# Two chained cross-attention layers on one core: row groups of 51 and 26 in place of 45 and 32, the first unit's order on TensorE and ScalarE, and where SyncE issues the x loads

## The chip, the cores and the metric

The kernel runs on one core of one Trainium2 chip. The metric is the time of one execution on the device in microseconds (us). A profile of one execution gives the time line of each engine; the time of an instruction in it is counted from the first instruction of the program. Granted clock is the share of full speed (2.4 GHz) that TensorE was given.

## What is computed

Two cross-attention layers follow each other. Queries are x (2 batches of 2048 rows, 512 channels); keys and values of both layers come from a context of 77 rows for each batch.

```python
# layer 0: one head of 512 channels, with a mask; residual
q = x @ Wq.T + bq; k = y @ Wk.T + bk; v = y @ Wv.T + bv
scores = where(mask == 0, NEG, q @ k.T)
x = softmax(scores) @ v + x
# layer 1: 16 heads of 32 channels, scaled by 1/sqrt(32); output projection, residual, layer norm
Q, K, V = ...                        # 16 heads each
context = softmax(Q @ K.T / sqrt(32)) @ V
x = context @ W_o.T + b_o + x
out = (x - mean) / sqrt(var + 1e-5) * gamma + beta
```

## The kernel before

The 4096 query rows are cut into 8 blocks of 512. A block has 4 units, one for each group of 4 heads (g = 0 to 3), so there are 32 units, and the Python loop over k writes a step for each: step k does the scores of unit k, the transposes and the context product of unit k-1, the query product of unit k+1, and a share of the output projection of the block before. Every engine has its own instruction list, written out by hand in this order; nothing is reordered by a scheduler, and semaphores tie the lists together. The weights of layer 0 are folded in the prologue: `a0`, `c0` give its scores straight from x, `u` carries its values through layer 1's query weights, `v0` through the output projection.

Precision is kept by splitting numbers into a high part (`x_h`, `wq_h`) and a rest (`x_l`, `wq_l`), both in fp32r. For the layer-0 probabilities a product of 77 rows needs three terms, high by high, high by rest, rest by high. They are packed into two matmuls: `p0_a` holds the 77 high rows and below them the first `TAIL` rows again, `p0_b` the 77 rest rows and below them the last `REST` of the high rows; `u_a`, `u_b`, `v0_a`, `v0_b` are packed to match. The rows below row 77 are copied on chip by DMAs: `stack_weights` and `stack_probs`, called here stack moves. Query matmuls 12 and 13 of a block's first unit wait for the stack moves of the block's `p0` (semaphore `p0_stacked`).

In layer 1 the four heads' probabilities of a unit (4 times 77 columns of `prob`) are transposed on TensorE in three chunks (`CHUNK`, L1063), which ScalarE copies to `pt` (L574). A head that lies across two chunks is put together in `pt_1` by two DMAs, `gather(i, k, 0)` and `gather(i, k, 1)` (L334, L336), called gathers 0 and 1 here; the context product (L1099) waits for both. Before, gather 0 and the first stack move copy 45 rows of 2 KB, gather 1 and the second stack move 32.

SyncE (SP) issues nearly all DMAs, strictly in its order. In a step with g = 3 that is: gather 0, the two stack moves, gather 1, the two halves of the next x (`next_x`, 512 KB each), the mask (`next_mask`), then a store. `next_x(i, b, first, last)` waits until GpSimd (POOL) has made the rests `x_l` of the chunks that it overwrites:

```python
wait(sp, xl_ready, CH * blocks(i, b) + last)
wait(sp, l0_done, blocks(i, b + 1))
```

Step 0 on TensorE (PE) is: scores of unit 0, all 14 query matmuls of unit 1, the rest of the projection of v1T, `layer0` of block 1 (its layer-0 scores), the transposes of v1 (`to_rows`). On ScalarE (ACT) it is: the 16 exps of unit 0, `round_q` of unit 1 (the copy of ps_q to q), four v1T copies, four roundings of wo (`wo_h`), two v1 copies. `scores` of a unit waits for `round_q` of it.

Of the kernel before, what the change touches and what calls it, by code (L numbers as in the profile page):

```python
# [25 lines left out]

REST = HEAD_DIM
TAIL = KEYS - REST  # L30
AROWS = KEYS + TAIL
BROWS = KEYS + REST
QUERY = OUTPUT = 3 * CH + 2
NEG = -1000000000.0
LN_EPS = 1e-05
# [8 lines left out]

CHUNKS = 3
SHIFT = HEAD_DIM
SPLIT = KEYS - SHIFT
SHIFTED = SHIFT + KEYS  # L50
CHUNK = ((0, KEYS + SPLIT), (KEYS + SPLIT, 3 * KEYS), (3 * KEYS, GCOLS))
LAST = BLOCKS - 1


def xattn_kernel(nc, xT, x, mask, ctxT, w0k, w0q, w0v, w1q, w1k, w1v, w1o, cols, rows, out):
# [7 lines left out]
    with ExitStack() as ctx:  # L63
        def sb(name, shape, dt=F32, stack=ctx):
            return stack.enter_context(nc.sbuf_tensor(name, shape, dt))
# [33 lines left out]
        wo_l = sb("wo_l", [P, CH, DIM], F32R)  # L99
        a0 = sb("a0", [P, CH, BATCH * KEYS])  # L100
        c0 = sb("c0", [P, BATCH * KEYS])
        u_a = sb("u_a", [AROWS, BATCH, DIM], F32R)
        u_b = sb("u_b", [BROWS, BATCH, DIM], F32R)
        v0_a = sb("v0_a", [AROWS, BATCH, DIM], F32R)
        v0_b = sb("v0_b", [BROWS, BATCH, DIM], F32R)
        k1T = sb("k1T", [P, CH, BATCH * KEYS])
        v1 = sb("v1", [KEYS, BATCH, DIM])
# [13 lines left out]
        n0 = sb("n0", [P, TILES, KEYS])  # L121
        m0 = sb("m0", [P, TILES, KEYS])
        stat0 = sb("stat0", [P, 3, TILES])
        p0_a = sb("p0_a", [AROWS, 2, BLOCK], F32R)
        p0_b = sb("p0_b", [BROWS, 2, BLOCK], F32R)
        q = sb("q", [P, 2, BLOCK])
        mx = sb("mx", [P, 2, GROUP_HEADS, TILES])
# [113 lines left out]
        def _(sp):  # L241
# [53 lines left out]
            def move(to, frm, done):  # L295

                sp.dma_start(f32(to), f32(frm)).then_inc(done, 16)

            def stack_weights(a, b, own, done, remaining, count):

                sp.wait_ge(remaining, count)
                move(a[KEYS:AROWS, own], rest[0:TAIL, own], done)
                move(b[KEYS:BROWS, own], rest[TAIL:KEYS, own], done)

            def stack_probs(i, b):

                if not block_exists(i, b):
                    return
                wait(sp, p0h_ready, blocks(i, b) + 1)
                move(p0_a[KEYS:AROWS, b % 2], p0_a[0:TAIL, b % 2], p0_stacked)  # L310
                move(p0_b[KEYS:BROWS, b % 2], p0_a[TAIL:KEYS, b % 2], p0_stacked)

            stack_weights(u_a, u_b, slice(0, 1), u_stacked[0], u_ready, 1)
            sp.wait_ge(p0_stacked, 32)
            next_x(0, 0, 0, 2)
            next_x(0, 0, 2, CH)
            next_mask(0, 0)
# [10 lines left out]
            def gather(i, k, c):  # L328

                if not unit_exists(i, k) or k == UNITS - 1:  # L330
                    return
                wait(sp, pt_ready, chunks(i, k, c) + 1)
                if c == 0:
                    sp.dma_start(pt_1[0:SPLIT], pt[KEYS:KEYS + SPLIT, 0]).then_inc(pt_moved, 16)  # L334
                else:
                    sp.dma_start(pt_1[SPLIT:KEYS], pt[0:SHIFT, 1]).then_inc(pt_moved, 16)  # L336

            def step(i, k):
                g, b = k % CH, k // CH
                gather(i, k - 1, 0)  # L340
                if g == 3:
                    stack_probs(i, b + 1)
                gather(i, k - 1, 1)
                if k == 1:
                    stack_weights(u_a, u_b, slice(1, 2), u_stacked[1], u_ready, 2)
                if k == 3:
                    sp.wait_ge(mm_u, BATCH)
                    sp.wait_ge(wq_ready, 2)
                    sp.wait_ge(wq_l_ready, 2)
                    load_rows(i, 0, 0)  # L350
                if g == 3:
                    next_x(i, b + 1, 0, 2)
                    next_x(i, b + 1, 2, CH)
                    next_mask(i, b + 1)
                    store(i, b - 1, 0)
                if k == 4:
                    for t in range(1, TILES):
                        load_rows(i, 0, t)
                if g == 3 and b == LAST - 1:
                    sp.wait_ge(xl_ready, CH * BLOCKS)  # L360
                    sp.wait_ge(xh_ready, CH * BLOCKS)
                    last_x = x[LAST % 2, TILES * (LAST // 2):TILES * (LAST // 2 + 1)]
                    sp.dma_start(last_y[:], last_x.rearrange("t p d -> p t d")).then_inc(ld_last, 16)
# [126 lines left out]
        def _(act):  # L490
# [53 lines left out]
            round_wq(0, 2)  # L544
            leave(bank[3:5], mm_v0T, v0T, cols_sb[:, 2], v0T_ready, first=0, last=2)
            exp0(0, 0)
            leave(bank[3:5], mm_v0T, v0T, cols_sb[:, 2], v0T_ready, first=2, last=CH)
            round_wq(2, CH)
            round_u(0)
            round_p0(0, 0)  # L550
            act.wait_ge(p0h_ready, 1)
            act.dma_start(f32(p0_a[KEYS:AROWS, 0]), f32(p0_a[0:TAIL, 0])).then_inc(p0_stacked, 16)
            act.dma_start(f32(p0_b[KEYS:BROWS, 0]), f32(p0_a[TAIL:KEYS, 0])).then_inc(p0_stacked, 16)
            act.wait_ge(bk1_ready, 1)
            leave(bank[1:3], mm_k1T, k1T, bk1_scaled, k1T_ready, scale=SCALE)
# [47 lines left out]
            def step(i, k):  # L603
                g, b = k % CH, k // CH
                if k <= UNITS:
                    round_ct(i, k - 2)
                transposed(i, k - 1, 0)
                exps(i, k, 0)
                if g == 3:
                    round_p0(i, b + 1)  # L610
                transposed(i, k - 1, 1)
                exps(i, k, 1)
                transposed(i, k - 1, 2)
                exps(i, k, 2)
# [12 lines left out]
                if type(i) is int and k == 1:
                    round_u(1)
                round_q(i, k + 1)
                if k == 0:  # L630
                    leave(bank[5:7], mm_v1T, v1T, cols_sb[:, 5], v1T_ready)
                    act.wait_ge(ld_w1o, 16)
                    for c in range(CH):
                        nc.scalar.activation(wo_h[:, c], raw3[:, c], ACT.Copy).then_inc(wo_h_ready, 1)
                    for v in range(BATCH):
                        act.wait_ge(mm_v1, v + 1)
                        nc.scalar.activation(v1[:, v], bank[5 + v][0:KEYS, :], ACT.Copy).then_inc(v1_ready, 1)
# [316 lines left out]
        def _(pe):  # L954
# [258 lines left out]
            def step(i, k):  # L1213
# [11 lines left out]
                if type(i) is int and k == CH + 1:  # L1225
                    pe.wait_ge(v0_stacked, 32)
                    pe.wait_ge(v0_copied, BATCH)
                    pe.wait_ge(wo_ready, CH)
                scores(i, k)
                if type(i) is int and k == 1:  # L1230
                    pe.wait_ge(v1_ready, BATCH)
                transposes(i, k - 1, 0)
# [22 lines left out]
                    fold(1, 2, CH)  # L1255
                if g == 0:
                    part(2)
                    if k == 0:
                        project(bank[5:7], raw1, ctxT_sb, mm_v1T, [ld_w1v, ld_w1v], 1, CH)
                    layer0(i, b + 1)  # L1260
                    if k == 0:
                        pe.wait_ge(v1T_ready, CH)
                        for v in range(BATCH):
                            to_rows(bank[5 + v], v1T, v, mm_v1)
# [46 lines left out]
```

## Time and profile before

| | us |
|---|---|
| median of 3 runs | 394.94 |
| the three runs | 394.95, 392.46, 394.94 |
| the profiled execution, its own time | 394.95 |
| its span, first to last instruction | 393.0 |
| mean granted clock | 0.993 |

The profiled execution's own time is 1.95 us over its span; that part lies outside of the instructions. Busy shares of the span: TensorE 96%, its weight loads 73%, VectorE 75%, ScalarE 63%, GpSimd 56%. A matmul's end in the profile is modelled, so its time on the path is read from the distance between starts.

### The profile page before, as it was taken

To read this page: it belongs to the slowest core of one execution; us is meant where nothing else is said; L and a number is where in the kernel's file an instruction comes from. 1 tells how busy PE (TensorE), PEld (TensorE's weight loads), DVE (VectorE), ACT (ScalarE), POOL (GpSimd) and SP (SyncE) were. 2 spreads that over 40 slices of the span, in tenths; PEclk is the share of its full clock that TensorE was granted. 3 is DMA by queue.
4 is the path that set the end of the run, shared out by engine and by line. 5 is a ranking of instruction groups with operands and counts; after the bars stand their busy time and mean duration, and the time that the engine had idled before them with its cause. 6 is when DMAs were issued, how large, how long until landed. Compare 5 with 4: busy or idle time off the path is not lost.

```text
span 393.0 us, 11993 instructions
## 1 busy us (share of the span) xinstructions
PE 377.4 (96%) x4860; PEld 286.7 (73%) x4860; DVE 295.1 (75%) x711; ACT 245.9 (63%) x749; POOL 222.0 (56%) x245
## 2 busy tenths in 40 slices
PE   8999998899999999999999999999999999799894
PEld 7878956577777787777777777778777777577663
DVE  0446587568867997799977996799778997457886
ACT  2343778765588666866487558856686648556820
POOL 0520655435647764785578664785478647733541
PEclk9999999999999999999999999999999999899999
DMA  8937410530042322522152224222243113322022
GB/s 309 392 125 231 123 39 20 189 107 4 18 157 98 98 71 65 176 94 64 44 177 77 85 72 155 99 98 72 83 147 118 30 57 92 138 97 71 19 107 107
DMA packets 22461, 42.52 MB, mean 108 GB/s; under 512 B 3685, under 2 KB 5221, under 8 KB 22279
## 3 DMA queue, kind: packets, MB, share of 16 engines
q1 hardware_dynamic: 21866, 41.06, 31.8%
q8 instruction: 39, 0.64, 0.7%
q10 hardware_dynamic: 540, 0.69, 0.5%
q14 instruction: 16, 0.12, 0.1%
HBM read 26.49 MB, written 8.39 MB: 89 GB/s over the span
## 4 chain that ended last, share of the span: by engine, by line
PE 82%; ACT 9%; DMA 4%; DVE 3%; issue 1%; SPq 0%; DVEq 0%
PE ps_q L1035 21%; PE ps_out L1124 21%; PE ps_t L1063 11%; PE ps_s L1049 7%; PE ps_pv L1099 6%; PE ps_out L995 5%; ACT prob L563 3%; ACT y L600 2%; PE ps_s L961 2%; DMA pt<-pt 2%; ACT pt L574 1%; PE ps_s L1142 1%; PE ps_s L974 1%; DMA raw<-in_w0k 1%; ACT q L524 1%
## 5 line engine op out<-in xcount | busy, mean ns | idle before, releaser
L418 POOL TENSOR_TENSOR prob<-prob,rc 128x308 f32<-128x308 f32 x128 | 91.9, 725 | 113.5 <-DVE rc L785 112.8
L563 ACT ACTIVATE prob<-ps_s,mx 128x77 f32<-128x77 f32 x512 | 120.5, 334 | 3.5 <-DVE mx L776 3.3
L574 ACT ACTIVATE pt<-ps_t 122x512 f32<-122x512 f32 (+2 forms) x93 | 55.6, 598 | 56.1 <-PE ps_t L1063 53.0
L783 DVE TENSOR_REDUCE sm<-prob 128x4 f32<-128x308 f32 x128 | 59.5, 465 | 25.6 <-ACT prob L563 25.1
L776 DVE TENSOR_REDUCE mx<-ps_s 128x4 f32<-128x308 f32 x128 | 53.7, 465 | 17.8 <-PE ps_s L1049 17.8
L1063 PE MATMUL ps_t<-ident,prob 128*122 128x128 f32 (+1 forms) x372 | 58.3, 279 | 1.7 <-ACT pt L574 1.6
L392 POOL TENSOR_TENSOR x_l<-x_raw,x_h 128x512 fp32r<-128x512 f32 x32 | 44.4, 1390 | 21.0 <-ACT x_h L506 10.8
L1063 PEld LDWEIGHTS ps_t<-ident,prob 128*122 128x122 f32 (+1 forms) x372 | 46.1, 153 | 13.0 <-issue 3.7
L1035 PE MATMUL ps_q<-x_h,wq_h 128*128 128x512 f32 x128 | 53.4, 417 | 0.0
L1035 PE MATMUL ps_q<-x_h,wq_l 128*128 128x512 f32 x128 | 53.0, 414 | 0.0
L1049 PEld LDWEIGHTS ps_s<-k1T,q 32*64 32x64 f32 x2048 | 26.2, 133 | 28.0 <-issue 15.9
L594 ACT ACTIVATE ct_h<-ps_pv 128x512 fp32r<-128x512 f32 x32 | 19.1, 596 | 43.0 <-PE ps_pv L1099 43.0
L1124 PE MATMUL ps_out<-wo_h,ct_h 128*128 128x512 f32 x112 | 45.3, 404 | 0.0
L1124 PE MATMUL ps_out<-wo_l,ct_h 128*128 128x512 f32 x112 | 44.4, 396 | 0.0
L1124 PE MATMUL ps_out<-wo_h,ct_l 128*128 128x512 f32 x112 | 44.2, 394 | 0.0
L434 POOL TENSOR_TENSOR y<-y,rows_sb 128x512 f32<-128x512 f32 x26 | 33.7, 1296 | 8.2 <-ACT y L600 8.2
L1035 PE MATMUL ps_q<-x_l,wq_h 128*128 128x512 f32 x128 | 38.1, 401 | 0.0
L1099 PE MATMUL ps_pv<-pt,v 77*32 77x512 f32 (+1 forms) x256 | 34.5, 609 | 2.3 <-DMA pt<-pt 2.3
L436 POOL TENSOR_TENSOR y<-y,rows_sb 128x512 f32<-128x512 f32 x26 | 33.8, 1301 | 2.0
L1049 PE MATMUL ps_s<-k1T,q 32*64 32x77 f32 x2048 | 31.6, 241 | 1.3 <-issue 0.5
L1035 PEld LDWEIGHTS ps_q<-x_l,wq_h 128*128 128x128 f32 x128 | 23.6, 188 | 5.6 <-issue 0.5
L1035 PEld LDWEIGHTS ps_q<-x_h,wq_h 128*128 128x128 f32 x128 | 24.4, 190 | 3.1
(134 smaller groups left out, 616.9 us busy)
## 6 DMA issues: line engine op xcount, KB each, us to landing
x_raw<-in_xT SPq DMA_DIRECT2D x14, 512.0 KB, 4.4
y<-in_x SPq DMA_DIRECT2D x28, 256.0 KB, 3.0
out<-y SPq DMA_DIRECT2D x28, 256.0 KB, 2.3
pt<-pt SPq DMA_DIRECT2D x31, 90.0 KB, 2.6
pt<-pt SPq DMA_DIRECT2D x31, 64.0 KB, 2.0
mask_sb<-in_mask SPq DMA_DIRECT2D x8, 154.0 KB, 4.7
raw<-in_w0q SPq DMA_DIRECT2D x4, 256.0 KB, 5.3
x_raw<-in_xT SPq DMA_DIRECT2D x1, 1024.0 KB, 7.7
```

The source lines that it names most:

```text
L392: nc.gpsimd.tensor_tensor(x_l[:, b % 2, c], x_raw[:, c], f32(x_h[:, b % 2, c]), ALU.subtract).then_inc(xl_ready, 1)
L418: nc.gpsimd.tensor_tensor(ap, ap, wide(rc[:, k % 2, h], KEYS), ALU.mult).then_inc(prob_done, 1)
L436: nc.gpsimd.tensor_tensor(y[:, t], y[:, t], rows_sb[:, 1], ALU.add).then_inc(beta_done, 1)
L563: e = nc.scalar.activation(prob[:, k % 2, t, h], ps_s[:, h, t * KEYS:(t + 1) * KEYS], ACT.Exp, bias=mx[:, k % 2, h, t:t + 1])
L574: nc.scalar.activation(pt[0:n, c], ps_t[0:n, :], ACT.Copy).then_inc(pt_ready, 1)
L776: nc.vector.reduce_max(mx[:, k % 2, h], ps_s[:, h, 0:TILES * KEYS].rearrange("p (t k) -> p t k", k=KEYS), AX_X, negate=True).then_inc(max_ ...
L783: nc.vector.reduce_sum(sm[:, k % 2, h], prob[:, k % 2, :, h], AX_X).then_inc(sum_done, 1)
L1035: mm = nc.tensor.matmul(ps_q[:], w, v, start=(m == 0), stop=(m == QUERY - 1))
L1049: mm = nc.tensor.matmul(ps_s[r:r + P // 2, h, t * KEYS:(t + 1) * KEYS], q[rows_of, k % 2, t * P + r:t * P + r + P // 2], k1T[rows_of, g, b ...
L1063: mm = nc.tensor.transpose(ps_t[0:n, t * P:(t + 1) * P], cols_of, ident[:])
L1099: mm = nc.tensor.matmul(ps_pv[h * HEAD_DIM:(h + 1) * HEAD_DIM, :], w, v, start=True, stop=True)
L1124: mm = nc.tensor.matmul(ps_out[:], w, v, start=(m == 0), stop=(m == OUTPUT - 1))
```

## The change

Four edits, in one diff.

1. Row groups. `TAIL` goes from 45 to 51 and `REST` from 32 to 26, so `p0_a`, `u_a`, `v0_a` have 128 rows in place of 122, and `p0_b` and its mates 103 in place of 109. The chunks of the transposes go from 122, 109, 77 columns to 128, 103, 77. Gather 0 and the first stack move copy 51 rows, gather 1 and the second stack move 26.
2. SyncE. In the prologue the wait for `p0_stacked` ahead of the first `next_x` is gone. In the loop the first half of x is issued at the end of step g = 2, the second half and the mask at the start of step g = 3, ahead of gather 0.
3. ScalarE in the prologue: `round_wq(2, CH)` goes ahead of the last two copies of v0T.
4. Step 0: TensorE does the v1T projection, `layer0` of block 1 and `to_rows` before the query matmuls of unit 1. ScalarE's v1T copies go between the exps, the v1 copies and wo roundings follow, and `round_q` of unit 1 comes last.

```diff
-REST = HEAD_DIM
-TAIL = KEYS - REST
+TAIL = P - KEYS
+REST = KEYS - TAIL
...
-SHIFT = HEAD_DIM
-SPLIT = KEYS - SHIFT
-CHUNK = ((0, KEYS + SPLIT), (KEYS + SPLIT, 3 * KEYS), (3 * KEYS, GCOLS))
+SPLIT = P - KEYS
+CHUNK = ((0, P), (P, 3 * KEYS), (3 * KEYS, GCOLS))
+SHIFT = 2 * KEYS - P
...
             stack_weights(u_a, u_b, slice(0, 1), u_stacked[0], u_ready, 1)
-            sp.wait_ge(p0_stacked, 32)
             next_x(0, 0, 0, 2)
...
             def step(i, k):
                 g, b = k % CH, k // CH
+                if g == 3:
+                    next_x(i, b + 1, 2, CH)
+                    next_mask(i, b + 1)
                 gather(i, k - 1, 0)
...
+                if g == 2:
+                    next_x(i, b + 1, 0, 2)
                 if g == 3:
-                    next_x(i, b + 1, 0, 2)
-                    next_x(i, b + 1, 2, CH)
-                    next_mask(i, b + 1)
                     store(i, b - 1, 0)
...
+            round_wq(2, CH)
             leave(bank[3:5], mm_v0T, v0T, cols_sb[:, 2], v0T_ready, first=2, last=CH)
-            round_wq(2, CH)
```

In the lists below p_a, p_b are `p0_a`, `p0_b`, and v is v1. TensorE in step 0, before: the query matmuls (L1035) stand ahead of the projection (L961), layer0 (L995) and to_rows (L982).

```order
L1049 MATMUL ps_s<-k1T,q 64x77 x32
L1035 MATMUL ps_q<-x_h,wq_h 128x512
...
L1035 MATMUL ps_q<-x_l,wq_h 128x512 x4
L1035 MATMUL ps_q<-p_a,u_a 128x512
L1035 MATMUL ps_q<-p_b,u_b 128x512
L961 MATMUL ps_t<-ctxT_sb,raw 128x154 x4
L961 MATMUL ps_pv<-ctxT_sb,raw 128x154 x8
L995 MATMUL ps_out<-a,x_raw 32x77 x64
L982 MATMUL ps_t<-ident,v1T 77x128 x4
L982 MATMUL ps_pv<-ident,v1T 77x128 x4
L1049 MATMUL ps_s<-k1T,q 64x77 x32
```

The same place after; line numbers are 3 higher.

```order
L1052 MATMUL ps_s<-k1T,q 64x77 x32
L964 MATMUL ps_t<-ctxT_sb,raw 128x154 x4
L964 MATMUL ps_pv<-ctxT_sb,raw 128x154 x8
L998 MATMUL ps_out<-a,x_raw 32x77 x64
L985 MATMUL ps_t<-ident,v1T 77x128 x4
L985 MATMUL ps_pv<-ident,v1T 77x128 x4
L1038 MATMUL ps_q<-x_h,wq_h 128x512
...
L1038 MATMUL ps_q<-x_l,wq_h 128x512 x4
L1038 MATMUL ps_q<-p_a,u_a 128x512
L1038 MATMUL ps_q<-p_b,u_b 128x512
L1052 MATMUL ps_s<-k1T,q 64x77 x32
```

The last query matmul of unit 1 now stands right ahead of the scores of unit 1. SyncE in steps 2 and 3, before, with what each row waits for:

```order
L334 DMA pt_1<-pt 45x512 [waits pt_ready]
L336 DMA pt_1<-pt 32x512 [waits pt_ready]
L334 DMA pt_1<-pt 45x512 [waits pt_ready]
L297 DMA p0_a<-p0_a 45x512 [waits p0h_ready]
L297 DMA p0_b<-p0_a 32x512
L336 DMA pt_1<-pt 32x512 [waits pt_ready]
L280 DMA y<-in_x 128x512 [waits wq_l_ready,wq_ready,mm_u]
L265 DMA x_raw<-in_xT 128x1024 [waits l0_done,xl_ready] x2
L274 DMA mask_sb<-in_mask 128x308 [waits sel0_done]
```

After:

```order
L332 DMA pt_1<-pt 51x512 [waits pt_ready]
L334 DMA pt_1<-pt 26x512 [waits pt_ready]
L264 DMA x_raw<-in_xT 128x1024 [waits l0_done,xl_ready] x2
L273 DMA mask_sb<-in_mask 128x308 [waits sel0_done]
L332 DMA pt_1<-pt 51x512 [waits pt_ready]
L296 DMA p0_a<-p0_a 51x512 [waits p0h_ready]
L296 DMA p0_b<-p0_a 26x512
L334 DMA pt_1<-pt 26x512 [waits pt_ready]
L279 DMA y<-in_x 128x512 [waits wq_l_ready,wq_ready,mm_u]
```

The x loads and the mask have moved ahead of step 3's gather 0, both stack moves and gather 1. ScalarE in step 0, before and then after:

```order
L563 ACTIVATE prob<-ps_s,mx 128x77 x16
L524 ACTIVATE q<-ps_q,cols_sb 128x512
L500 ACTIVATE v1T<-ps_t,cols_sb 128x154 x2
L500 ACTIVATE v1T<-ps_pv,cols_sb 128x154 x2
L634 ACTIVATE wo_h<-raw 128x512 x4
L637 ACTIVATE v<-ps_t 77x512
L637 ACTIVATE v<-ps_pv 77x512
```

```order
L563 ACTIVATE prob<-ps_s,mx 128x77 x8
L500 ACTIVATE v1T<-ps_t,cols_sb 128x154 x2
L563 ACTIVATE prob<-ps_s,mx 128x77 x8
L500 ACTIVATE v1T<-ps_pv,cols_sb 128x154 x2
L634 ACTIVATE v<-ps_t 77x512
L634 ACTIVATE v<-ps_pv 77x512
L637 ACTIVATE wo_h<-raw 128x512 x4
L524 ACTIVATE q<-ps_q,cols_sb 128x512
```

The copy to q now stands behind the v1 copies and the wo roundings.

## Rows read from the trace of the kernel before

**Rows 1.** The page's first part: busy time of TensorE, its share of the span, instructions.

```profile
PE 377.4 (96%) x4860; PEld 286.7 (73%) x4860; DVE 295.1 (75%) x711; ACT 245.9 (63%) x749; POOL 222.0 (56%) x245
```

**Rows 2.** Waits of TensorE, whole span: us in total, times, longest.

```profile
PE ps_pv L1099 <- DMA pt<-pt: 2.3, 2, 2.0
...
PE ps_q L1035 <- DMA p_b<-p_a: 0.8, 1, 0.8
```

**Rows 3.** Time line of TensorE in step 0: start us, us, what.

```profile
40.17 1.22 PE L961 MATMUL ps_t<-ctxT_sb,raw 128*128 128x154 f32 x8
...
46.72 0.95 PE L1049 MATMUL ps_s<-k1T,q 32*64 32x77 f32 x64
```

**Rows 4.** Time line of ScalarE in steps 0 and 1.

```profile
44.08 2.19 ACT L634 ACTIVATE wo_h<-raw 128x512 fp32r<-128x512 f32 x4
46.39 0.59 ACT L637 ACTIVATE v<-ps_t 77x512 f32<-77x512 f32 x1
...
56.12 0.69 ACT L524 ACTIVATE q<-ps_q,cols_sb 128x512 f32<-128x512 f32 x1 [0.33 <-PE ps_q L1035]
```

**Rows 5.** The chain that ended last, steps 2, 3, 28; a DMA from issue to landing.

```profile
60.91 3.02 DMA pt<-pt
...
69.41 3.32 DMA p_b<-p_a
...
333.69 5.61 DMA pt<-pt
```

**Rows 6.** Time lines in step 3: GpSimd, SyncE (issues), TensorE.

```profile
66.92 1.29 POOL L392 TENSOR_TENSOR x_l<-x_raw,x_h 128x512 fp32r<-128x512 f32 x1
...
68.59 0.78 SPq L297 DMA_DIRECT2D p_a<-p_a  x1
69.41 0.57 SPq L297 DMA_DIRECT2D p_b<-p_a  x1
...
72.04 0.85 SPq L265 DMA_DIRECT2D x_raw<-in_xT  x2
...
72.78 0.50 PE L1035 MATMUL ps_q<-p_a,u_a 122*128 122x512 f32 x1 [0.84 <-DMA p_b<-p_a]
```

**Rows 7.** DMA queues (packets, MB, share of 16 engines) and issues (KB, us to landing).

```profile
q1 hardware_dynamic: 21866, 41.06, 31.8%
q8 instruction: 39, 0.64, 0.7%
...
x_raw<-in_xT SPq DMA_DIRECT2D x14, 512.0 KB, 4.4
...
pt<-pt SPq DMA_DIRECT2D x31, 90.0 KB, 2.6
pt<-pt SPq DMA_DIRECT2D x31, 64.0 KB, 2.0
```

**Rows 8.** Time lines in step 7: GpSimd, SyncE, TensorE.

```profile
106.42 1.27 POOL L392 TENSOR_TENSOR x_l<-x_raw,x_h 128x512 fp32r<-128x512 f32 x1
...
110.53 0.56 SPq L297 DMA_DIRECT2D p_b<-p_a  x1
...
114.86 0.39 PE L1035 MATMUL ps_q<-p_a,u_a 122*128 122x512 f32 x1
```

**Rows 9.** Time lines in step 28: SyncE, TensorE.

```profile
330.93 0.39 SPq L363 DMA_DIRECT2D x_raw<-in_x  x1
332.08 0.88 SPq L334 DMA_DIRECT2D pt<-pt  x1
...
339.43 1.52 PE L1099 MATMUL ps_pv<-pt,v 77*32 77x512 f32 x8 [2.02 <-DMA pt<-pt]
```

**Rows 10.** A window behind that wait: busy time by engine, PEclk, DMA share, GB/s.

```profile
339.40:343.00 3.60, 3.57 (x77) 2.15 (x77) 0.66 (x2) 0.60 (x2) 3.52 (x4) 0.57 0.04 9
```

**Rows 11.** The chain, step 7: transposes of chunk 1 (109 columns), of chunk 2 (77).

```profile
109.75 0.44 PE ps_t L1063 x4
...
111.82 0.45 PE ps_t L1063 x4
```

More of the change, by code:

```diff
@@ L25 @@
 KC = GROUP_HEADS
-REST = HEAD_DIM
-TAIL = KEYS - REST
-AROWS = KEYS + TAIL
-BROWS = KEYS + REST
+TAIL = P - KEYS
+REST = KEYS - TAIL
+BROWS = REST + KEYS
 QUERY = OUTPUT = 3 * CH + 2
@@ L101, in xattn_kernel @@
         c0 = sb("c0", [P, BATCH * KEYS])
-        u_a = sb("u_a", [AROWS, BATCH, DIM], F32R)
+        u_a = sb("u_a", [P, BATCH, DIM], F32R)
         u_b = sb("u_b", [BROWS, BATCH, DIM], F32R)
-        v0_a = sb("v0_a", [AROWS, BATCH, DIM], F32R)
+        v0_a = sb("v0_a", [P, BATCH, DIM], F32R)
         v0_b = sb("v0_b", [BROWS, BATCH, DIM], F32R)
@@ L123, in xattn_kernel @@
         stat0 = sb("stat0", [P, 3, TILES])
-        p0_a = sb("p0_a", [AROWS, 2, BLOCK], F32R)
+        p0_a = sb("p0_a", [P, 2, BLOCK], F32R)
         p0_b = sb("p0_b", [BROWS, 2, BLOCK], F32R)
@@ L301, in stack_weights @@
                 sp.wait_ge(remaining, count)
-                move(a[KEYS:AROWS, own], rest[0:TAIL, own], done)
+                move(a[KEYS:P, own], rest[0:TAIL, own], done)
                 move(b[KEYS:BROWS, own], rest[TAIL:KEYS, own], done)
@@ L309, in stack_probs @@
                 wait(sp, p0h_ready, blocks(i, b) + 1)
-                move(p0_a[KEYS:AROWS, b % 2], p0_a[0:TAIL, b % 2], p0_stacked)
+                move(p0_a[KEYS:P, b % 2], p0_a[0:TAIL, b % 2], p0_stacked)
                 move(p0_b[KEYS:BROWS, b % 2], p0_a[TAIL:KEYS, b % 2], p0_stacked)
             stack_weights(u_a, u_b, slice(0, 1), u_stacked[0], u_ready, 1)
-            sp.wait_ge(p0_stacked, 32)
             next_x(0, 0, 0, 2)
@@ L333, in gather @@
                 if c == 0:
-                    sp.dma_start(pt_1[0:SPLIT], pt[KEYS:KEYS + SPLIT, 0]).then_inc(pt_moved, 16)
+                    sp.dma_start(pt_1[0:SPLIT], pt[KEYS:P, 0]).then_inc(pt_moved, 16)
                 else:
@@ L551, in _ @@
             act.wait_ge(p0h_ready, 1)
-            act.dma_start(f32(p0_a[KEYS:AROWS, 0]), f32(p0_a[0:TAIL, 0])).then_inc(p0_stacked, 16)
+            act.dma_start(f32(p0_a[KEYS:P, 0]), f32(p0_a[0:TAIL, 0])).then_inc(p0_stacked, 16)
             act.dma_start(f32(p0_b[KEYS:BROWS, 0]), f32(p0_a[TAIL:KEYS, 0])).then_inc(p0_stacked, 16)
@@ L612, in step @@
                 exps(i, k, 1)
+                if k == 0:
+                    leave(bank[5:7], mm_v1T, v1T, cols_sb[:, 5], v1T_ready, first=0, last=2)
                 transposed(i, k - 1, 2)
@@ L618, in step @@
                 exps(i, k, 3)
+                if k == 0:
+                    leave(bank[5:7], mm_v1T, v1T, cols_sb[:, 5], v1T_ready, first=2, last=CH)
                 if g == 1:
@@ L626, in step @@
                     normalise(i, b - 2, 2)
+                if k == 0:
+                    for v in range(BATCH):
+                        act.wait_ge(mm_v1, v + 1)
+                        nc.scalar.activation(v1[:, v], bank[5 + v][0:KEYS, :], ACT.Copy).then_inc(v1_ready, 1)
+                    act.wait_ge(ld_w1o, 16)
+                    for c in range(CH):
+                        nc.scalar.activation(wo_h[:, c], raw3[:, c], ACT.Copy).then_inc(wo_h_ready, 1)
                 if type(i) is int and k == 1:
@@ L629, in step @@
                 round_q(i, k + 1)
[L630 to L637, printed above, removed]
                 if g == 0 and b == LAST:
@@ L1229, in step @@
                 scores(i, k)
+                if k == 0:
+                    project(bank[5:7], raw1, ctxT_sb, mm_v1T, [ld_w1v, ld_w1v], 1, CH)
+                    layer0(i, b + 1)
+                    pe.wait_ge(v1T_ready, CH)
+                    for v in range(BATCH):
+                        to_rows(bank[5 + v], v1T, v, mm_v1)
                 if type(i) is int and k == 1:
@@ L1257, in step @@
                     part(2)
[L1258 to L1264, printed above, removed]
+                    if k > 0:
+                        layer0(i, b + 1)
                 elif g == 3:
```

## Prediction

> **What bounds the kernel.** I read the busy shares first: TensorE is busy 96% of the span and no other engine over 75% [rows 1]. A modelled end can hide a wait, so the waits come next: only two of TensorE's waits on a DMA are of any size, 2.3 us for `pt` (two times, one of them 2.0) and 0.8 us for `p_b` [rows 2]. So TensorE's own instruction list sets the time. A reordering that leaves its work alone can win only the few waits that are there, and can lose by making new ones. Next I read where those waits stand: in steps 2 and 3, where no output projection of an earlier block fills the step, and in step 28 [rows 5, 6, 9]. The rest of the argument goes by four places: step 0, steps 2 and 3, step 7 as the pattern for later steps with g = 3, and step 28.
>
> **Row groups on the engines: 0.** The number of matmuls, transposes and copies is the same; only chunk widths change. Four transposes take 0.44 us in the chain with 109 columns and 0.45 with 77 [rows 11], so width costs nothing there. At 128 columns, wider than any of these, nothing is shown. Were the time in proportion to the width, four transposes of 128 columns would take 0.52 us in place of 0.44, which over 31 units makes 2.4 us. I take 0, since 32 columns more (77 to 109) cost nothing, and keep 2.4 as the bound; a gain has no row for it. Copies have 512 elements per row either way.
>
> **Step 0 on TensorE and ScalarE (term A): +1.0.** Before, TensorE did 6.55 us of other work between the last query matmul of unit 1 and the scores of unit 1, from 40.17 to 46.72 [rows 3], and the copy to q lay under it. Now that work comes first, and the last query matmul starts one matmul ahead of 46.72, at 46.5. From its start to the scores: 0.39 for the matmul, as for an equal one [rows 8], 0.69 for ScalarE's copy [rows 4], and by estimate 0.2 for two hand-overs, 1.3 us in place of 0.24. That is +1.0. ScalarE has to be free by 46.9: the two v1 copies (0.59 each) and four roundings (2.19) [rows 4] start when `to_rows` is done, which is one query product (14 matmuls, 3.4 us by the 0.24 used above) ahead, at 43.4, and take 3.4, to 46.8. This cover is just enough; it may cost up to 0.5 more. Moving `layer0` forward gives VectorE its work for block 1 earlier, which TensorE does not wait for in step 1; 0, and at best -0.5. The x load that `layer0` needs is issued 2 us earlier (next paragraph) and lands 4.4 us after issue [rows 7], well ahead. ScalarE's swap of `round_wq` and v0T: two roundings of 0.55 each (a quarter of 2.19) fill a gap in which ScalarE would wait for TensorE; 0.
>
> **SyncE in the prologue: 0.** Without the wait for `p0_stacked` the x load starts earlier. Nobody waited for it. It now shares the DMA engines with the last stack moves of the prologue, which may cost 0 to 0.5 us; I take 0.
>
> **Step 2 (term C): -0.3.** Gather 1 took 3.02 us from issue to landing [rows 5] against 2.0 in the median [rows 7], and the two waits for `pt` sum to 2.3 with one of 2.0 [rows 2], so this one cost 0.3. Gather 1 had 32 rows, now 26. The late landings (3.02, 3.32, 5.61) [rows 5] are all moves of 32 rows. The queue of instruction fetches moved 39 packets of 16 KB in 0.7% of 16 engines' span, 1.1 us each [rows 7]; a move that uses the engine with such a packet waits that long, which is just the 1.0 to 1.3 us that two of them were late. I take it that 26 rows are not dealt to all 16 engines as 32 are, and lose this wait.
>
> **Step 3 (term D): +2.1.** This is the largest cost. `next_x` waits for the rest of the last chunk of x, which GpSimd ends at 66.92 + 1.29 = 68.21 [rows 6]. Gather 0, both stack moves and gather 1 now queue behind it. Issues: second half of x and mask 0.42 each (half of 0.85), gather 0 and the first stack move 0.78 each, so the second stack move is issued no sooner than 68.21 + 0.84 + 1.56 = 70.6 in place of 69.41 [rows 6]. By then GpSimd runs about 1.0 late (term A), which makes it 71.6. It used to land 3.32 after issue. Now 666 KB are queued right ahead, and the bound from above is 5.61, a move behind a load of 1 MB [rows 5, 9]; from below it is 2.0 [rows 7]. I take 4.0, nearer to 3.32, since the load ahead is smaller and some of it is through by then: 75.6 in place of 72.73, that is 2.9 later, of which A and C had made 0.7 (+1.0 - 0.3) already. D is 2.1 to 2.2; I take 2.1. With 2.0 it would be +0.1, with 5.6 +3.7. TensorE would then sit idle for some 3 us where it sat 0.84.
>
> **Later steps with g = 3, and the other gathers: 0.** In step 7 GpSimd has the last rest at 106.42 + 1.27 = 107.69, so x and mask are issued by 108.5 and the stack moves hardly later than now. The second one is issued at 110.53 and wanted at 114.86 [rows 8]: 4.3 us, which hides landings up to that. Five steps (7, 11, 15, 19, 23) are like this. If this cover is gone, each costs what the landing exceeds 4.3 by. Loading x earlier hides nothing new: no engine waits for it.
>
> **How rows are dealt to DMA engines.** A packet of about 2 KB takes 31.8% of 16 times 393 us over 21866, that is 0.091 us [rows 7]. If a move is dealt in equal shares, 45 rows go as 15 engines by 3, 32 as 16 by 2, 26 as 13 by 2, but 51 has only 3 by 17: 1.55 us on three engines in place of 0.27. Then a 51-row move lands near 2.6 + 1.3 = 3.9. Two of these and the share of x and mask stand ahead of the second stack move on the same three engines: in step 3, x arrives there at about 70.2, takes 24 packets (2.2), then 36 (3.3), which gives 75.7 with 0.5 for the end; the 4.0 above agrees. In step 7 the same sum gives 107.69 + 0.8 + 5.5 + 0.5 = 114.5, only 0.4 ahead of 114.86.
> The Trainium skill, page "DMA: Bandwidth & Descriptors", section "Why a DMA increments its semaphore by 16 and not by 1", has this rule: the engines of a copy are the largest number up to 16 that divides the outermost size, the lowest-numbered ones; that gives the same 15, 16, 3 and 13, and by it the sum stays as it is. The rows here agree only so far as late landings fell on 32-row moves.
>
> **Step 28 (term E): -2.6.** A 1 MB load is issued at 330.93, gather 0 at 332.08, gather 1 at 333.69; gather 1 lands 5.61 later and TensorE waits 2.02 [rows 5, 9]. Right behind, 3.6 us run at a granted clock of 0.57 [rows 10], almost all at the lower of the two levels (1.2 GHz), after TensorE had been idle: 3.6 times 0.43 is 1.5 us lost. With 26 rows, off the engine that is late, gather 1 should land 1.2 sooner (the excess of step 2 and 3, 1.0 to 1.3, is the nearest row), the wait is 0.8, like the 0.84 of step 3 behind which no slow stretch follows, and 1.4 of the clock comes back. Bounds: 0 (gather 1 waits for the load itself) to -3.5.
>
> **Sum.** Against the profiled execution: span 393.0 + 1.0 - 0.3 + 2.1 - 2.6 = 393.2, and 1.95 outside of it: **395.2 us**, no change beside the median of 394.94. The second of the three runs was 392.46, about what E holds, so that wait may not be in every run.
>
> **Rivals.**
> Slower: the 3 us idle in step 3 bring the lower clock as in step 28, +1.5 (a wait of 2.02 did, one of 0.84 did not), and in the five later steps the second stack move lands over 4.3 us after issue. With two 51-row moves on three engines I had 0.4 us to spare; a landing of 4.9 costs 0.5 in each, 2.6 in five. Together 395.2 + 1.5 + 2.6 = 399.3. It decides from a landing of 4.3 us on. For it: the sum of packets, and the waits before; against it: most moves landed within 2.6 [rows 7].
> E stays out: gather 1 waits for the load of 1 MB whatever its rows; 397.8. For it: gather 0, not of 32 rows, was issued 1.6 us earlier and had the load ahead too.
> D stays out: the stack move lands 2 to 3 us after issue, as most do; 395.2 - 2.1 = 393.1. Against it: two of three late ones were in steps 2 and 3.
> D and A both hidden and E at its bound: 395.2 - 2.1 - 1.0 - 0.9 = 391.2, or a little less.
> The 128-column chunk costs 2.4: 397.6.
>
> **Chances.** About 1% is what a measurement of this kernel can tell from no change, here 391.0 to 398.9. Forecast 0.44, D out 0.18, E out 0.13, 128 columns 0.05, slower rival 0.13 (nearly all over 398.9), all good 0.07 (most of it under 391.0). Faster by over 1%: 0.06; slower by over 1%: 0.13; within: 0.81. The range runs from 391.8 to 399.4, which leaves out the last case and the far end of the slower one.
>
> **What the profile after would show.** A: TensorE idle about 1 us ahead of the scores of unit 1. C: no wait for `pt` in step 2. D: the second stack move issued about 71.6, `ps_q` waiting about 3 us for it, or not. Row groups: 51-row moves landing near 3.9 against 2.6, 26-row moves at 2.0. E: no wait over 1 us at step 28 and a granted clock of 1.00 behind it. The prediction is wrong if TensorE's starts in a step like 7 lie further apart, or if a slow stretch follows step 3.

## The result and the profile after

The changed kernel takes 407.51 us in the median of 4 runs (405.58 to 409.05), the kernel before 393.77 in the same comparison. The ratio is 1.0348, interval 1.0284 to 1.0411: slower by 3.5%, against a forecast of no change. The profiled execution took 406.91, its span is 405.0, its mean granted clock 0.989. That is 12.0 us more span than before.

The first part of the page after: busy time, and the granted clock in 40 slices.

```profile
PE 380.1 (94%) x4860; PEld 287.3 (71%) x4860; DVE 292.2 (72%) x711; ACT 245.0 (60%) x749; POOL 221.4 (55%) x245
...
PEclk9999999879999999999999999999999999999998
```

TensorE's busy time rose by 2.7 us only [rows 1]; the rest of the 12 is time in which it waits. Its waits after:

```profile
PE ps_q L1038 <- DMA p_b<-p_a: 8.7, 7, 4.6
PE ps_pv L1102 <- DMA pt<-pt: 4.5, 3, 3.2
...
PE ps_s L1052 <- ACT q L524: 0.8, 1, 0.8
```

Before, the wait for `p_b` was 0.8 us, once [rows 2]. Now it is 8.7 in seven places: the prologue, step 3, and each of the five later steps with g = 3. The chain that ended last, after, has a landing of the second stack move in every one of them (start us, us from issue to landing). With 51 rows the profile has no landing of each move by itself; the figure runs from the issue of the second stack move to the last update of the semaphore that both moves raise, which is what TensorE waits for.

```profile
30.00 6.02 DMA p_b<-p_a
...
73.32 6.30 DMA p_b<-p_a
...
119.67 4.98 DMA p_b<-p_a
...
163.57 4.72 DMA p_b<-p_a
...
205.97 4.92 DMA p_b<-p_a
...
249.26 5.46 DMA p_b<-p_a
...
292.81 5.31 DMA p_b<-p_a
...
345.86 6.81 DMA pt<-pt
```

Step 3 is the dearest place. SyncE's and TensorE's time lines there, after:

```profile
70.98 0.33 SPq L264 DMA_DIRECT2D x_raw<-in_xT  x1
71.36 0.42 SPq L273 DMA_DIRECT2D mask_sb<-in_mask  x1
71.84 0.73 SPq L332 DMA_DIRECT2D pt<-pt  x1
72.62 0.66 SPq L296 DMA_DIRECT2D p_a<-p_a  x1
73.32 0.79 SPq L296 DMA_DIRECT2D p_b<-p_a  x1
...
79.67 0.79 PE L1038 MATMUL ps_q<-p_a,u_a 128*128 128x512 f32 x1 [4.61 <-DMA p_b<-p_a]
```

The x load and the mask go first, two moves of 51 rows follow, and the move of 26 rows behind them lands 6.30 us after its issue. TensorE sits idle for 4.61 us where it sat 0.84 [rows 6]. Then it is granted half of the full speed, 1.2 GHz, for 6.8 us. The window from 78.40, after (columns as in rows 10):

```profile
78.40:85.10 6.70, 5.43 (x79) 2.96 (x80) 0.96 (x3) 1.28 (x2) 0.07 (x1) 0.50 0.04 14
```

To place the 12 us I measured each step as the distance between the starts of the scores of two units. The table has this for before and after and for the experiments below; "7...23" is the mean of steps 7, 11, 15, 19, 23, "low clock" are the starts of stretches at 1.2 GHz between the prologue and the end of the program, with their length.

| kernel | scores 0 start | step 0 | 2 | 3 | 4 | 7...23 | 28+29 | low clock |
|---|---|---|---|---|---|---|---|---|
| before | 35.92 | 10.80 | 8.05 | 9.36 | 8.74 | 10.48 | 22.26 | 339.9 (3.4) |
| after | 37.95 | 11.81 | 8.39 | 14.50 | 9.76 | 11.07 | 22.07 | 78.4 (6.8) |
| rows_51 | 37.04 | 10.80 | 7.79 | 12.04 | 10.37 | 10.76 | 23.20 | 75.4 (6.8), 348.5 (3.4) |
| order_45 | 36.28 | 12.70 | 7.82 | 9.90 | 8.74 | 10.48 | 20.52 | none |
| order_50 | 35.85 | 13.23 | 7.87 | 9.96 | 10.24 | 10.52 | 21.01 | 77.1 (3.4) |
| sp_old_51 | 38.53 | 12.10 | 7.79 | 10.73 | 8.74 | 10.67 | 20.01 | none |
| rows_47 | 42.46 | 11.10 | 12.16 | 17.67 | 11.66 | 16.73 | 21.73 | nine |
| rows_44 | 35.76 | 10.81 | 7.78 | 8.45 | 8.80 | 10.51 | 22.73 | 342.5 |
| step0_only_45 | 36.47 | 13.04 | 8.33 | 9.38 | 8.73 | 10.48 | 22.28 | 341.8 |
| sp_only_45 | 36.35 | 10.82 | 7.80 | 10.23 | 9.91 | 10.48 | 22.11 | 75.0, 341.2 |
| gather_51 | 36.32 | 13.55 | 7.79 | 12.41 | 9.09 | 10.47 | 24.80 | 77.8 (3.4), 347.4 (6.8) |
| stack_51 | 38.43 | 11.80 | 7.77 | 11.48 | 10.10 | 10.47 | 20.61 | 79.0 (3.4) |
| mix_44_45 | 35.82 | 10.80 | 7.80 | 8.18 | 8.73 | 10.48 | 22.15 | 339.5 |
| mix_44_49 | 36.19 | 10.82 | 7.77 | 8.35 | 8.76 | 10.47 | 20.26 | none |

After less before: prologue +2.0, step 0 +1.0, step 2 +0.3, step 3 +5.1, step 4 +1.0, the five later steps together +3.0, steps 28 and 29 -0.2, step 24 -0.6, step 1 -0.3, all else +0.5. Before rounding the sum is 12.0.

### The profile page after: what moved, and what is told of

It reads as the page before. It is cut to its first block, busy times and chain, and to the rows that moved or that the text cites. A ratio compares the mean times of both kernels' runs of the same rounds, so it can differ in the third digit from the quotient of the medians.

```text
span 405.0 us, 11993 instructions
## 1 busy us (share of the span) xinstructions
PE 380.1 (94%) x4860; PEld 287.3 (71%) x4860; DVE 292.2 (72%) x711; ACT 245.0 (60%) x749; POOL 221.4 (55%) x245
## 3 DMA queue, kind: packets, MB, share of 16 engines
HBM read 26.49 MB, written 8.39 MB: 86 GB/s over the span
## 4 chain that ended last, share of the span: by engine, by line
PE 72%; DMA 11%; ACT 6%; DVE 5%; SPq 2%; POOL 2%; issue 1%; ACTq 0%; DVEq 0%
PE ps_q L1038 19%; PE ps_out L1127 16%; DMA p_b<-p_a 9%; PE ps_t L1066 9%; PE ps_pv L1102 7%; PE ps_s L1052 7%; PE ps_out L998 5%; ACT prob L563 3%; DMA pt<-pt 2%; ACT pt L574 1%; PE ps_s L964 1%; PE ps_s L1145 1%; PE ps_s L977 1%; SPq L296 1%; POOL x_l L392 1%
## 5 line engine op out<-in xcount | busy, mean ns | idle before, releaser
L574 ACT ACTIVATE pt<-ps_t 128x512 f32<-128x512 f32 (+2 forms) x93 | 55.5, 597 | 58.8 <-PE ps_t L1066 55.3
L1066 PE MATMUL ps_t<-ident,prob 128*128 128x128 f32 (+1 forms) x372 | 58.3, 279 | 1.8 <-ACT pt L574 1.6
L1066 PEld LDWEIGHTS ps_t<-ident,prob 128*128 128x128 f32 (+1 forms) x372 | 46.0, 153 | 12.9 <-issue 3.6
L524 ACT ACTIVATE q<-ps_q,cols_sb 128x512 f32<-128x512 f32 x32 | 22.6, 705 | 9.3 <-PE ps_q L1038 9.2
```

Of the source, the lines that this page charges most:

```text
L574: nc.scalar.activation(pt[0:n, c], ps_t[0:n, :], ACT.Copy).then_inc(pt_ready, 1)
L1066: mm = nc.tensor.transpose(ps_t[0:n, t * P:(t + 1) * P], cols_of, ident[:])
```

## Experiments

The main theory: a move of 51 rows runs on three DMA engines by 17 packets each, moves of this kind queue on the same engines, and what is issued behind them lands late. The rival: the order of issues alone (x ahead of the stack moves) or the order of step 0 makes the loss, whatever the rows. Each time is compared with runs of the kernel before on the same chip.

**rows_51: the rows alone.** Before, with two lines changed.

```diff
-REST = HEAD_DIM
+REST = 26
...
-SHIFT = HEAD_DIM
+SHIFT = 26
```

> The kernel before with the row groups alone changed: 51 and 26 rows in place of 45 and 32; every engine's order is that of before. Theory 1 (few engines: a move of 51 rows runs as 17 rows on each of 3 DMA engines, and a second one queues behind the first): second stack moves land 3.5 to 4.5 us after issue in place of 2.1, TensorE waits for them in the prologue and in step 3, and the time rises by 2 to 5 us, ratio 1.005 to 1.013. Theory 2 (order: the x loads ahead of the moves make them late, the row counts do not matter): the same as before, ratio 0.998 to 1.002, or a little faster as 26 rows miss the late engine.

Measured: 401.77 us, ratio 1.0166 (1.0099 to 1.0232). The rows alone cost 1.7%, with no x load ahead of the moves. Its chain shows the landings of the second stack move in the prologue, step 3 and step 7:

```profile
30.20 4.91 DMA p_b<-p_a
...
70.50 4.80 DMA p_b<-p_a
...
115.91 5.18 DMA p_b<-p_a
```

Step 3 was 3.32 before [rows 5]. Both the time and the landings are above what was expected (1.013 and 4.5 us at most). A slow stretch of 6.8 us follows step 3 here as well.

**order_45: the order alone.** After, with before's rows.

```diff
-TAIL = P - KEYS
-REST = KEYS - TAIL
-BROWS = REST + KEYS
+REST = HEAD_DIM
+TAIL = KEYS - REST
+AROWS = KEYS + TAIL
+BROWS = KEYS + REST
...
-CHUNK = ((0, P), (P, 3 * KEYS), (3 * KEYS, GCOLS))
-SHIFT = 2 * KEYS - P
+SHIFT = HEAD_DIM
+SPLIT = KEYS - SHIFT
+CHUNK = ((0, KEYS + SPLIT), (KEYS + SPLIT, 3 * KEYS), (3 * KEYS, GCOLS))
```

> The changed kernel with the row groups set back to 45 and 32; all changes of order stay. Theory 1: most of the loss goes. What is left is step 0 (+1.0) and SyncE's later issue in step 3 (+1.3 to 2), so ratio 1.003 to 1.009. Theory 2: the loss stays, ratio 1.025 to 1.035, with TensorE waiting 3 us and more in step 3.

Measured: 396.73 us, ratio 1.0071 (1.0040 to 1.0102). TensorE's waits in it:

```profile
PE ps_pv L1103 <- DMA pt<-pt: 1.7, 1, 1.7
PE ps_q L1039 <- DMA p_b<-p_a: 1.4, 1, 1.4
PE ps_out L999 <- issue: 1.1, 2, 0.7
PE ps_s L1053 <- ACT q L525: 0.8, 1, 0.8
```

The wait for `p_b` falls from 8.7 to 1.4 us: with x ahead, but moves of 45 rows (15 engines by 3), the second stack move of step 3 lands 2.22 us after issue. The later steps are at 10.48 again. What is left of the loss is in step 0, +1.9, and in step 3, +0.5; steps 28 and 29 give 1.7 of it back.

**order_50: the order, with moves of 50 and 27 rows.** It has almost as many rows as the change, but 10 engines by 5 and 9 by 3. The edit is that of order_45 with `REST = 27` and `SHIFT = 27`.

> The changed kernel with 50 and 27 rows: one row less in the long moves, but 50 rows can be dealt as 10 engines by 5 and 27 as 9 by 3. Theory 1: within 1 us of order_45 and 10 us faster than the changed kernel. A theory 3, that the size of the moves or the nearly full width of the chunks (127 columns) costs: as slow as the changed kernel, ratio 1.03.

Measured: 398.41 us, ratio 1.0102 (1.0063 to 1.0141). One row less than the change, and the later steps are 10.52 in place of 11.07, step 3 is 9.96 in place of 14.50. It is 9.1 us faster than the changed kernel and 1.7 us over order_45, where 1 us was expected; in the profiles step 4 is 1.5 us longer than in order_45, behind a slow stretch. It is not the size of the move that costs, but the number of packets that one engine gets.

**rows_47: as few engines as can be.** 47 has no divisor up to 16 but 1. Before, with 47 and 30 rows.

```diff
-REST = HEAD_DIM
+REST = 30
...
-SHIFT = HEAD_DIM
+SHIFT = 30
```

> The kernel before with 47 and 30 rows in place of 45 and 32. 47 has no divisor up to 16 but 1. Theory 1 (equal shares over a number of DMA engines that divides the rows): a long move is 47 packets of 0.084 us on one engine, 3.9 us, it lands 6 us after issue in place of 2.6, two in a row make the second stack move 9 us late, and TensorE waits in every step with g = 3: ratio 1.06 or more, far worse than 51 rows (1.017). Theory 3 (the number of rows or the width of the chunk costs): between 45 and 51 rows, ratio under 1.01.

Measured: 469.34 us, ratio 1.1943 (1.1880 to 1.2006). Two rows more than before cost 19%, far over the 6% that was the least expected. Its waits of TensorE, and one piece of its chain, in step 3:

```profile
PE ps_q L1035 <- DMA p_b<-p_a: 34.7, 7, 6.1
PE ps_pv L1099 <- DMA pt<-pt: 15.2, 11, 3.7
PE ps_q L1035 <- DMA u_b<-rest: 5.0, 1, 5.0
```

```profile
81.42 9.53 DMA p_b<-p_a
```

In this trace the median packet of 2 KB takes 84 ns on its engine; by that two moves of 47 are 7.9 us on one engine (an estimate), most of the 9.53. The granted clock is 0.923 in the mean, with nine slow stretches behind the waits. The Trainium skill, page "DMA: Bandwidth & Descriptors", section "Why a DMA increments its semaphore by 16 and not by 1", gives a copy the largest number of engines up to 16 that divides its outermost size; the three runs agree, with 1.1943 for 1 engine, 1.0166 for 3, and 1.0102 for 10 in the changed order.

**rows_44: before, with 44 and 33 rows** (11 engines by 4 and by 3; `REST = 33`, `SHIFT = 33`).

> The kernel before with 44 and 33 rows, dealt by theory 1 as 11 engines by 4 and 11 by 3, so no move uses all 16 engines. If the late landings of before (32-row moves) come from one engine that is busy with fetches and loads, the waits for pt in steps 2 and 28 and the one for p_b in step 3 shrink or go, up to 2 us together, ratio 0.992 to 0.998. If not: 0.999 to 1.003.

Measured: 395.54 us, ratio 1.0039 (1.0014 to 1.0065). Steps 2 and 3 are 0.3 and 0.9 shorter than before, and yet the kernel is no faster, where a ratio of 0.992 to 0.998 was expected. All transposes of chunks 0 and 1 in this kernel and before, by shape (busy us in total, ns of one | idle before):

```profile
L1063 PE MATMUL ps_t<-ident,prob 128*121 128x128 f32 x124 | 22.4, 303 | 0.3 <-issue 0.3
...
L1063 PE MATMUL ps_t<-ident,prob 128*110 128x128 f32 x124 | 18.6, 272 | 0.0
```

```profile
L1063 PE MATMUL ps_t<-ident,prob 128*122 128x128 f32 x124 | 21.0, 291 | 0.1
...
L1063 PE MATMUL ps_t<-ident,prob 128*109 128x128 f32 x124 | 18.6, 272 | 0.0
```

With 121 columns the 124 transposes of chunk 0 take 1.4 us more than with 122, or 45 ns for each unit. order_50, with 127 columns, has 22.5 us and 305 ns, and after, with 128, 21.0 and 292. So in chunk 0 width alone does not explain it, and both slower widths are odd. But odd width is no rule for every chunk: chunk 1 takes 272 ns with 109 columns as with 110, and also with 103 in after, 105 in mix_44_49 and 104 in order_50. These ends are modelled; by the starts, the later steps are 10.51 and 10.52 us with 121 and 127 columns against 10.48. The cause is not shown.

**sp_old_51: after, with SyncE's loop as before.**

```diff
-                if g == 3:
-                    next_x(i, b + 1, 2, CH)
-                    next_mask(i, b + 1)
...
-                if g == 2:
-                    next_x(i, b + 1, 0, 2)
                 if g == 3:
+                    next_x(i, b + 1, 0, 2)
+                    next_x(i, b + 1, 2, CH)
+                    next_mask(i, b + 1)
```

> The changed kernel with SyncE's order in the loop set back to that of before (x loads and mask behind gather 1 in steps with g = 3); 51 and 26 rows, the missing prologue wait and the step 0 order stay. Theory 1: waits of the five later steps go (they had 2 us of cover), the prologue wait of 1.5 us and part of step 3's stay, ratio 1.010 to 1.018. Theory 2: all but step 0 goes, ratio 1.003.

Measured: 398.47 us, ratio 1.0132 (1.0065 to 1.0200), 9.0 us under the changed kernel. Step 3 is 10.73 in place of 14.50, the later steps 10.67 in place of 11.07, and no slow stretch follows. So x ahead of the stack moves is dear with long moves; the next run has the same order with short ones.

**sp_only_45: SyncE's loop order alone, in before.** The reverse of the edit above.

> The kernel before with SyncE's loop order alone changed (x loads and mask ahead of gather 0 in steps with g = 3), 45 and 32 rows. The queue behind the x loads makes the second stack move land late: step 3 is 0.5 to 1.5 us longer (9.9 to 10.9 in place of 9.4), later steps with g = 3 as before (10.5), ratio 1.001 to 1.004.

Measured: 394.80 us, ratio 1.0025 (1.0000 to 1.0051). Step 3 is 0.9 and step 4 1.2 longer, the latter by a slow stretch behind a wait of 1.6 us. With 45 rows this order costs at most 0.5% of the whole. The rows alone cost 1.7% and all changes of order alone 0.7%, together 3.5%: about 1% comes only where both meet, and these two runs place it in SyncE's order in the loop.

**step0_only_45: step 0's order on TensorE and ScalarE alone, in before.**

```diff
+                if k == 0:
+                    project(bank[5:7], raw1, ctxT_sb, mm_v1T, [ld_w1v, ld_w1v], 1, CH)
+                    layer0(i, b + 1)
+                    pe.wait_ge(v1T_ready, CH)
+                    for v in range(BATCH):
+                        to_rows(bank[5 + v], v1T, v, mm_v1)
```

> The kernel before with the step 0 order of TensorE and ScalarE alone changed. The prediction's term A: step 0 is 1.0 us longer (11.8 in place of 10.8), the rest as before, ratio 1.002 to 1.004. Rival: the earlier layer0 work of VectorE takes waits out of steps 1 to 3, ratio 0.998 to 1.000.

Measured: 396.57 us, ratio 1.0073 (1.0043 to 1.0104). The expected ratio was 1.002 to 1.004. Step 0 takes 13.04 in place of 10.80. Two waits of TensorE make most of that:

```profile
43.04 1.39 PE L998 MATMUL ps_out<-a,x_raw 128*32 128x77 f32 x67 [1.08 <-issue]
...
49.50 0.95 PE L1052 MATMUL ps_s<-k1T,q 32*64 32x77 f32 x64 [0.78 <-ACT q L524]
```

The second is the copy to q, as forecast. The first stands in the middle of `layer0`: TensorE waits for nothing that the profile shows, 1.08 us. After shows no such wait in that place; its 128 matmuls run through in one row:

```profile
42.18 2.50 PE L998 MATMUL ps_out<-a,x_raw 128*32 128x77 f32 x128
```

**gather_51 and stack_51: each half of the rows, in the changed order.** In gather_51 the stack moves have 45 and 32 rows and the gathers 51 and 26 (`REST = HEAD_DIM`, `SHIFT = 26`); in stack_51 it is the reverse (`REST = 26`, `SHIFT = HEAD_DIM`).

> The changed kernel's order with 51 and 26 rows in the gathers alone; the stack moves have 45 and 32. Theory 1 (packets queued on three engines): only one long move of 17 packets per engine stands ahead of the second stack move, so it lands 1.3 us sooner than in the changed kernel; no wait in the prologue, none in the five later steps with g = 3, step 3 of 10 to 11 us in place of 14.5. Ratio 1.008 to 1.015. If either long move alone did the harm it would be near 1.035.

> The changed kernel's order with 51 and 26 rows in the stack moves alone; the gathers have 45 and 32. Theory 1: the prologue wait of 1.5 us comes back (two long moves, of u and of p, stand there together), step 3 is 11 to 12 us, later steps nearly free. Ratio 1.012 to 1.020.

Measured: 402.61 us, ratio 1.0222 (1.0180 to 1.0264), and 399.62, ratio 1.0145 (1.0114 to 1.0176). stack_51 is as expected. gather_51 is above its range of 1.008 to 1.015: in its profile the wait in `layer0` is 1.58 us (step 0 takes 13.55), step 3 takes 12.41, and steps 28 and 29, with a slow stretch of 6.8 us, 24.80. In both the later steps are at 10.47, and the second stack move of step 3 lands 3.72 and 3.63 us after issue, not 6.30. Against the 11.07 of both together this shows the queue: one long move ahead is covered, two are not. The start is late in stack_51 alone (38.43 against 36.32), so the late start comes from stack moves of 51 rows.

**mix_44_45 and mix_44_49: before, with other numbers of rows.** They take 44 and 33 for the stack moves (`REST = 33`), and 45 and 32, or 49 and 28 (`SHIFT = 28`, 7 engines by 7 and 14 by 2), for the gathers, so that chunk 0 has an even width.

> The order of before, gathers of 45 and 32 rows as before, stack moves of 44 and 33. By theory 1 no stack move uses the sixteenth engine, and the wait for the second one in step 3 (0.84 us) goes; chunk widths are those of before, so the 0.05 us a step of an odd first chunk does not appear. Expected 0.5 to 1.5 us faster, ratio 0.996 to 0.999; with no effect of the engine 1.000.

> As mix_44_45, with gathers of 49 and 28 rows (7 engines by 7, 14 by 2; chunks of 126 and 105 columns). Gather 1 misses the late engine too: the waits in step 2 (0.3) and step 28 (2.0) shrink. Expected 1 to 3 us faster than before, ratio 0.992 to 0.998. Against it: gather 0 takes 7 packets in a row, 0.3 us more.

Measured: 393.42 us, ratio 0.9985 (0.9960 to 1.0010), and 394.63, ratio 1.0021 (0.9996 to 1.0046). Step 3 is 1.0 to 1.2 shorter than before in both, and in mix_44_45 TensorE never waits for `p_b`. A gain of 1.4 us would be 0.4%; neither interval shows one, and for mix_44_49 a ratio of 0.992 to 0.998 had been expected. The span of mix_44_49 in its profile, 390.7, is the shortest of all, as steps 28 and 29 had no slow stretch in that execution, but its timed runs don't bear that out. No version beats the kernel before by what can be measured.

## Why the prediction was wrong

**Main step that failed: the landing of the second stack move.** The text took 4.0 us in step 3, covered landings (up to 4.3) in the later steps, and 0 in the prologue. Measured were 6.30, then 4.72 to 5.46, and 6.02. The places that hang on it grew by 5.1 us in step 3 with 1.0 in step 4, 3.0 in the later steps and 2.0 at the start: 11.1 us, where the forecast had 2.1 (term D) in all. These 9.0 us are most of the 11.8 by which the span of 405.0 missed the forecast of 393.2; term E, which did not come, makes 2.4 more, and step 2 0.6. The mechanism had been written down, three engines by 17 and two such moves ahead, and rows_51, rows_47, order_50, gather_51 and stack_51 confirm it. Its size was too small. The sum of packets left 0.4 us to spare in step 7, and that margin was taken for cover; the measured landing there is 4.98, 0.7 over the 4.3. In step 3 the same sum was added up short: 70.2 + 2.2 + 3.3 and 0.5 for the end is 76.2, not 75.7, which is a landing of 4.6 and does not agree with 4.0. Why landings are near 5 us even without x ahead (4.91, 4.80 and 5.18 in rows_51), where two moves of 17 packets make 2.9 at 84 ns, was not settled.

**Term A, step 0 +1.0.** It held in after, +1.0, with the wait on the copy to q as the visible part (0.8). But it held by luck: the same order alone costs 2.2, and 1.9 in order_45, since the wait in the middle of `layer0` joins in. Its rows in order_45 and gather_51:

```profile
42.52 1.40 PE L999 MATMUL ps_out<-a,x_raw 128*32 128x77 f32 x67 [0.75 <-issue]
```

```profile
43.40 1.40 PE L999 MATMUL ps_out<-a,x_raw 128*32 128x77 f32 x67 [1.58 <-issue]
```

The wait stands ahead of the 62nd of the 128 matmuls in each of the four kernels that have it (these two, order_50 and step0_only_45) and ends between 42.5 and 43.4. All four start the scores of unit 0 at 35.9 to 36.5. After, sp_old_51 and stack_51 start them at 38.0 to 38.5, come to the 62nd matmul at about 43.4 or later (an estimate from 1.27 us for the first 61), and show no wait. What TensorE waits for is not shown. But a late start and this wait stand in for each other in part: the scores of unit 1 start at 49.75 in after and at 48.98 in order_45, 0.8 us apart where those of unit 0 are 1.7 apart. The 2.0 us of the prologue are therefore not a loss that comes on top of step 0 in full.

The text also gave 0, at best -0.5, for the earlier work on block 1. Step 1 takes 10.03 us in place of 10.29 in after, and 10.04 in order_45 and step0_only_45, so this order gives 0.25 back there.

**Prologue 0.** +2.0 instead. The second stack move of block 0 was issued at 30.00 and landed 6.02 later. TensorE's time line, after:

```profile
36.26 0.47 PE L1038 MATMUL ps_q<-p_a,u_a 128*128 128x512 f32 x1 [1.49 <-DMA p_b<-p_a]
```

The text priced only the missing wait on SyncE there, 0 to 0.5, and forgot that the prologue's stack moves have 51 rows too. rows_51, with that wait still in place, starts 1.1 late; sp_old_51, without it, 2.6; order_45, without it but with 45 rows, 0.4. So the missing wait is dear only with long moves, as far as these runs can tell: rows_51 also keeps ScalarE's order of before.

**Term C, step 2 -0.3.** In after TensorE waits 0.66 for `pt`, and step 2 is 0.3 longer. In most other kernels it is 7.77 to 7.87, so -0.2 to -0.3, in sp_only_45 (7.80) with the very rows of before too. That 26 rows escape a late engine is not shown.

**Term D, step 3 +2.1.** The issue side was right: 2.36 us from GpSimd's last rest (ended 70.96) to the issue of the second stack move, 2.40 forecast. It came at 73.32 and not 71.6, since the start was 2.0 late. The landing was wrong, above. Then came the part that the slower rival had: the low clock, from 78.4 for 6.8 us. It covers 3.0 us of TensorE's work in step 3, some 1.3 to 1.5 us lost, and 2.5 us in step 4.

**Later steps 0.** +0.43, 0.49, 0.39, 0.90 and 0.77. TensorE's waits for the stack moves in these five steps are 0.31 to 0.82, 2.6 in all. The wait in step 7, after:

```profile
124.69 0.50 PE L1038 MATMUL ps_q<-p_a,u_a 128*128 128x512 f32 x1 [0.37 <-DMA p_b<-p_a]
```

**Row groups on the engines 0.** Right: the transposes with 128 columns take 292 ns each and those with 122 291, and steps 5, 6 and 8, which have no wait for a move, differ from before by less than 0.03 us.

**Term E, step 28 -2.6.** Gather 1 lands 6.81 us after issue, later than the 5.61 before [rows 5], so 26 rows gained it nothing. TensorE waits 3.24 us there, after:

```profile
352.81 1.07 PE L1102 MATMUL ps_pv<-pt,v 77*32 77x512 f32 x8 [3.24 <-DMA pt<-pt]
```

And no slow stretch follows this longer wait. The window behind it, after:

```profile
352.80:356.00 3.20, 3.19 (x80) 2.14 (x81) 1.21 (x3) 1.22 (x3) 3.04 (x4) 1.00 0.04 10
```

The longer wait and the clock kept cancel: -0.2. Over the runs this place varies from 20.01 to 24.80, with 20.52 in order_45, which has before's rows in its moves. The landing of gather 1 there varies too: 4.75 us in sp_old_51, 6.49 in rows_51 and 6.80 in gather_51 with 26 rows, 5.28 in order_45 and 5.36 in stack_51 with 32. It should have been a term with a spread, not a gain.

**Rivals.** The slower one's mechanism came in, long moves and low clock, but at 407.5 and not 399.3. It had landings of 4.9 in the later steps (4.7 to 5.5 measured), but left the forecast landing of 4.0 in step 3 as it was, had no loss in the prologue, and kept term E at -2.6. Steps 3 and 4 make 2.5 of the missing 8 us, the prologue 2.0 and term E 2.4.

## What to carry to other kernels

Before you change the number of partitions in a small copy on chip, divide it: what counts is how many packets the busiest DMA engine gets, summed over all moves that queue on the same engines. 51 rows (3 engines by 17) cost 1.7% alone, 47 (1 by 47) 19%, 44 rows 0.4%; and in the changed order 50 rows cost 0.3% more than 45 (1.0102 against 1.0071). Where your own sum leaves 0.4 us of cover in five places, price it as gone, and follow a changed size through every place that uses it, the prologue too.

## What the runs showed of the hardware

The 45 ns more for each unit in chunk 0 with 121 and 127 columns was not expected, and its cause is open. Neither was the issue time on SyncE expected, which does not go by the bytes. All gather 0 issues of before (45 rows) and of rows_47 (47 rows): shortest/median/longest ns.

```profile
L334 SPq DMA_DIRECT2D pt<-pt x31: 779/859/1017, 49.4 to 365.2; - x31
```

```profile
L334 SPq DMA_DIRECT2D pt<-pt x31: 621/644/683, 56.1 to 433.6; - x31
```

With the engines counted as above, a move on 15 takes 859 ns to issue, 51 rows on 3 take 727, 47 on 1 take 644. The number of engines is not the whole of it, as the 32 rows of gather 1 in before, on 16, take 525.

The low clock follows some idle times and not others. 4.61 us of idle in step 3 of after brought 6.8 us of it. Before, 2.02 in step 28 brought 3.4 [rows 9, 10], and in sp_only_45 1.6 was followed by one. Two pairs have nearly the same idle time in the same place. In step 3, rows_51 and sp_old_51:

```profile
75.35 0.76 PE L1035 MATMUL ps_q<-p_a,u_a 128*128 128x512 f32 x1 [2.26 <-DMA p_b<-p_a]
```

```profile
77.53 0.50 PE L1037 MATMUL ps_q<-p_a,u_a 128*128 128x512 f32 x1 [2.24 <-DMA p_b<-p_a]
```

The first was followed by 6.8 us at 1.2 GHz, the second by none. In step 28 it was 3.24 in after, with none, and in gather_51, with 6.8 us:

```profile
347.95 1.94 PE L1103 MATMUL ps_pv<-pt,v 77*32 77x512 f32 x8 [3.20 <-DMA pt<-pt]
```

So the length of the idle time alone does not decide it; what does stays open.
